# A bias added by a bf16 product over three parts, and loads split by need, in a graph layer on one core

**Profiler page.** The page is one execution under the profiler, slowest core; times in us unless marked ns, Lnnn a source line. Parts: engine busy times, 40 slices in busy tenths (PEclk is TensorE's granted clock), DMA queues, the critical chain, the costliest instruction groups (busy, mean ns, idle before and its releaser), DMA issues. The chain is left out here.

```text
span 1360.0 us, 10213 instructions
## 1 busy us (share of the span) xinstructions
PE 438.0 (32%) x1903; PEld 270.3 (20%) x1903; DVE 799.2 (59%) x1639; ACT 156.2 (11%) x451; POOL 804.9 (59%) x840
## 2 busy tenths in 40 slices
PE   4999774432111121211212121121212112121296
PEld 2555443221011010100101010110101001010175
DVE  6921999965555555555545555555554555556466
ACT  1222222110000000000000000000000000000056
POOL 0000000067777777777777777777777777777574
PEclk9999997665555555555555555555555555555599
DMA  3222110056666666666666666666666666666456
GB/s 94 76 76 75 38 38 19 26 166 209 221 197 222 219 202 229 198 223 206 207 224 209 217 198 222 212 205 224 205 219 202 220 210 202 227 207 216 152 161 197
DMA packets 79706, 240.50 MB, mean 177 GB/s; under 512 B 17821, under 2 KB 24970, under 8 KB 79690
## 3 DMA queue, kind: packets, MB, share of 16 engines
q0 software_dynamic: 39984, 109.24, 28.8%
q1 hardware_dynamic: 39706, 131.09, 26.2%
HBM read 124.30 MB, written 115.95 MB: 177 GB/s over the span
## 5 line engine op out<-in xcount | busy, mean ns | idle before, releaser
L364 POOL DMA_INDIRECT ring<-h_rows,nbr_now x782 | 755.2, 966 | 498.3 <-ACT nbr_now L608 260.4
L895 DVE SCALAR_TENSOR_TENSOR runmax<-runmax,same_now,ring 128x256 f32<-128x256 f32 x782 | 381.3, 488 | 441.0 <-DMA ring<-h_rows,nbr_now 419.4
L512 PE MATMUL tp<-hot_i,hot_p 128*128 128x50 bf16 x782 | 40.9, 218 | 717.2 <-DVE hot_i L872 717.2
L512 PEld LDWEIGHTS tp<-hot_i,hot_p 128*128 128x128 bf16 x782 | 34.8, 119 | 749.3 <-DVE hot_i L872 749.3
L870 DVE TENSOR_TENSOR hot_p<-bp,node_p 128x2176 bf16<-128x2176 f32 x46 | 111.4, 2421 | 4.9 <-issue 4.3
L492 PE MATMUL mm_ps<-w_cat,xt 128*125 128x256 f32 x200 | 102.8, 667 | 23.0 <-ACT xt L417 23.0
L699 DVE TENSOR_TENSOR ring<-ring 128x256 f32<-128x256 f32 (+5 forms) x238 | 106.7, 448 | 3.5
L700 DVE TENSOR_TENSOR ring<-ring 128x256 f32<-128x256 f32 (+5 forms) x238 | 106.1, 446 | 0.0
L417 ACT COPY xt<-xt_ps 128x250 f32<-128x250 f32 x150 | 55.2, 369 | 360.8 <-PE xt_ps L388 313.5
L406 PE MATMUL mm_ps<-w_cat,xt 128*125 128x256 f32 x200 | 94.7, 624 | 0.7 <-ACT xt L417 0.2
L608 ACT COPY nbr_now<-nbr 128x17 int32 (+1 forms) x46 | 9.4, 206 | 541.3 <-DVE runmax L895 540.7
(11 more groups left out here) (109 smaller groups left out, 372.3 us busy)
## 6 DMA issues: line engine op xcount, KB each, us to landing
running_max<-runmax SPq DMA_DIRECT2D x92, 640.0 KB
running_max<-runmax SPq DMA_DIRECT2D x46, 512.0 KB
running_max<-runmax SPq DMA_DIRECT2D x46, 384.0 KB, 3.2
ring<-h_rows,nbr_now POOLq DMA_INDIRECT x782, 3.1
x_again<-in_x SPq DMA_DIRECT2D x50, 125.0 KB
runmax<-in_x SPq DMA_DIRECT2D x10, 560.0 KB
h_rows<-runmax SPq DMA_DIRECT2D x10, 560.0 KB
out_y<-base SPq DMA_DIRECT2D x10, 560.0 KB
```

The source lines that it names most:

```text
L364: pool.indirect_dma_start(ring[:, h * HR + r, :], None, h_dram, bass.IndirectOffsetOnAxis(ap=nbr_now[:, h, r:r + 1], axis=0)).then_inc(s_r ...
L512: ins = pe.matmul(cnt_ps, hot_p[:, h, r, :], hot_i[:, h, r, :], start=False, stop=False, skip_group_check=True)
L895: dve.scalar_tensor_tensor(out=runmax[:, slot, :], in0=runmax[:, slot - 1 if slot else 2 * HR - 1, :], scalar=same_now[:, h, r:r + 1], in1 ...
```

**Timings so far.**

| what | before |
|---|---|
| time, median of 3 runs | 1366.04 us (1363.19 to 1366.04) |
| profiled execution: its own time | 1362.6 us |
| profiled execution: span of the records | 1360.0 us |
| TensorE busy (matmul) | 438.0 us, 32% |
| VectorE busy | 799.2 us, 59% |
| ScalarE busy | 156.2 us, 11% |
| GpSimd busy | 804.9 us, 59% |

**Task.**

```python
neighbors = input_matrix[edge_trg]
neighbors_repr = relu(neighbors @ fc_w + fc_b)
aggregated = segment_max(neighbors_repr, edge_src, num_segments=n_nodes)
aggregated = maximum(aggregated, 0.0)
concat = concatenate([input_matrix, aggregated], axis=1)
x = layernorm(x + concat @ weights_matrix)
```

**Change tried.** The bias is loaded into rows 0, 32 and 64 of a cleared tile of 96 rows. GpSimd splits it into three bf16 parts whose sum is the fp32 value (round, subtract, round the rest, subtract, round), and copies part n into row n * 32 of `bias_parts`, whose other rows are zero. The third product of an h tile becomes one bf16 product of a 96 x 125 tile of ones with the 96 x 256 parts. The load of the constants is split in four, with a semaphore for each use; the bias, fc_w and both first groups of x are loaded ahead of the other weights. The first h tile now waits for the identity, fc_w and the bias parts, no longer for `w_cat`, which the later base tiles await. The copy of the iota to PSUM moves from ScalarE at the start to VectorE after the sort.

```diff
--- before.py
+++ after.py
@@ -60,6 +60,9 @@
 NORM_AFTER = [[], [], [0], [1, 2], [3, 4]]
 EPS = 1e-5
 
+BIAS_ROWS = (0, 32, 64)
+BIAS_K = 96
+
 
 C_ID, C_TRI, C_IOTA, C_SIGN, C_ROW, C_ONE = 0, P, 2 * P, 3 * P, 3 * P + 8, 4 * P
 C_ALL = 5 * P
@@ -89,7 +92,13 @@
         cst = sb("cst", [P, C_ALL], F32)
         w_cat = sb("w_cat", [P, DC, 2 * D], F32)
         w2 = sb("w2", [P, DC, D], F32)
-        bias = sb("bias", [1, D], F32)
+        bias = sb("bias", [BIAS_K, D], F32)
+        bias_head = sb("bias_head", [BIAS_K, D], BF16)
+        bias_rest = sb("bias_rest", [BIAS_K, D], F32)
+        bias_next = sb("bias_next", [BIAS_K, D], BF16)
+        bias_last = sb("bias_last", [BIAS_K, D], BF16)
+        bias_parts = sb("bias_parts", [BIAS_K, D], BF16)
+        ones_b = sb("ones_b", [BIAS_K, NP], BF16)
         x_again = sb("x_again", [P, 2, D], F32)
         xt = sb("xt", [P, 2, DC, P], F32)
         ring = sb("ring", [P, 2 * HR, D], F32)
@@ -163,7 +172,14 @@
         s_src = sem("src_loaded")
         s_dst = sem("dst_loaded")
         s_consts = sem("consts_loaded")
+        s_sign = sem("signs_loaded")
+        s_ident = sem("identity_loaded")
+        s_fcw = sem("fc_weights_loaded")
         s_weights = sem("weights_loaded")
+        s_bias_zero = sem("bias_rows_cleared")
+        s_bias_ld = sem("bias_rows_loaded")
+        s_bias_step = sem("bias_steps")
+        s_bias = sem("bias_parts_ready")
         s_x = [sem(f"x_loaded_{s}") for s in range(2)]
         s_wcat = sem("w_cat_ready")
         s_xt_t = sem("x_transposed")
@@ -263,18 +279,23 @@
         def _(sp):
             sp.dma_start(src_in[0:NP, :], src.rearrange("(p c) -> p c", c=EC)).then_inc(s_src, 16)
             sp.dma_start(dst_in[0:NP, :], dst.rearrange("(p c) -> p c", c=EC)).then_inc(s_dst, 16)
-            sp.dma_start(cst[:, :], consts).then_inc(s_consts, 16)
+            sp.dma_start(cst[:, C_SIGN:C_ROW + 1], consts[:, C_SIGN:C_ROW + 1]).then_inc(s_sign, 16)
+            sp.dma_start(cst[:, C_ID:C_ID + P], consts[:, C_ID:C_ID + P]).then_inc(s_ident, 16)
 
             def load_x(g):
                 for part in PARTS:
                     sp.dma_start(xg[g % 2][part, :, :], x_tiles[part, g * HG:(g + 1) * HG, :]).then_inc(s_x[g % 2], 16)
 
+            sp.wait_ge(s_bias_zero, 1)
+            for row in BIAS_ROWS:
+                sp.dma_start(bias[row:row + 1, :], fc_b.rearrange("(a n) -> a n", a=1)).then_inc(s_bias_ld, 16)
+            sp.dma_start(w_cat[:, :, 0:D], fc_w.rearrange("(c p) n -> p c n", c=DC)).then_inc(s_fcw, 16)
             load_x(0)
-            sp.dma_start(w_cat[:, :, 0:D], fc_w.rearrange("(c p) n -> p c n", c=DC)).then_inc(s_weights, 16)
+            load_x(1)
             sp.dma_start(w_cat[:, :, D:2 * D], wm[0:D, :].rearrange("(c p) n -> p c n", c=DC)).then_inc(s_weights, 16)
             sp.dma_start(w2[:, :, :], wm[D:2 * D, :].rearrange("(c p) n -> p c n", c=DC)).then_inc(s_weights, 16)
-            sp.dma_start(bias[:, :], fc_b.rearrange("(a n) -> a n", a=1)).then_inc(s_weights, 16)
-            load_x(1)
+            sp.dma_start(cst[:, C_TRI:C_SIGN], consts[:, C_TRI:C_SIGN]).then_inc(s_consts, 16)
+            sp.dma_start(cst[:, C_ONE:C_ONE + P], consts[:, C_ONE:C_ONE + P]).then_inc(s_consts, 16)
 
             sp.wait_ge(s_acc, 1)
             for h in range(2):
@@ -345,8 +366,27 @@
         @block.gpsimd
         def _(pool):
 
-            pool.wait_ge(s_consts, 16)
-            pool.wait_ge(s_weights, 64)
+            pool.memset(bias[:, :], 0.0).then_inc(s_bias_zero, 1)
+            pool.memset(bias_parts[:, :], 0.0).then_inc(s_bias_step, 1)
+            pool.memset(ones_b[:, :], 1.0).then_inc(s_bias_step, 1)
+            pool.wait_ge(s_bias_ld, 16 * len(BIAS_ROWS))
+            pool.tensor_copy(bias_head[:, :], bias[:, :]).then_inc(s_bias_step, 1)
+            pool.wait_ge(s_bias_step, 3)
+            pool.tensor_tensor(bias_rest[:, :], bias[:, :], bias_head[:, :], ALU.subtract).then_inc(s_bias_step, 1)
+            pool.wait_ge(s_bias_step, 4)
+            pool.tensor_copy(bias_next[:, :], bias_rest[:, :]).then_inc(s_bias_step, 1)
+            pool.wait_ge(s_bias_step, 5)
+            pool.tensor_tensor(bias_rest[:, :], bias_rest[:, :], bias_next[:, :], ALU.subtract).then_inc(s_bias_step, 1)
+            pool.wait_ge(s_bias_step, 6)
+            pool.tensor_copy(bias_last[:, :], bias_rest[:, :]).then_inc(s_bias_step, 1)
+            pool.wait_ge(s_bias_step, 7)
+            for n, part in enumerate((bias_head, bias_next, bias_last)):
+                row = BIAS_ROWS[n]
+                pool.tensor_copy(bias_parts[row:row + 1, :], part[row:row + 1, :]).then_inc(s_bias, 1)
+                pool.wait_ge(s_bias, n + 1)
+
+            pool.wait_ge(s_ident, 16)
+            pool.wait_ge(s_weights, 32)
             for c in range(DC):
                 diag = w_cat[:, c, D + c * P:D + (c + 1) * P]
                 pool.tensor_tensor(diag, diag, ident, ALU.add)
@@ -404,7 +444,7 @@
                 pe.wait_ge(s_h, g * HG + j + 1)
                 for c in range(DC):
                     pe.matmul(mm_ps[0:NP, slot, 0:D], xt[:, slot, c, 0:NP], w_cat[:, c, 0:D], start=(c == 0), stop=False)
-                pe.matmul(mm_ps[0:NP, slot, 0:D], ones[0:1, 0:NP], bias[0:1, :], start=False, stop=True).then_inc(s_mm, 1)
+                pe.matmul(mm_ps[0:NP, slot, 0:D], ones_b[:, :], bias_parts[:, :], start=False, stop=True).then_inc(s_mm, 1)
 
             turn(*tiles[0])
             for n, tile in enumerate(tiles):
@@ -450,7 +490,9 @@
 
         @block.tensor
         def _(pe):
-            pe.wait_ge(s_wcat, 1)
+            pe.wait_ge(s_ident, 16)
+            pe.wait_ge(s_fcw, 16)
+            pe.wait_ge(s_bias, len(BIAS_ROWS))
             for s in range(2):
                 h_products(pe, group_tiles(s, s))
             with pe.Fori(1, LOOPED // 2) as b:
@@ -495,11 +537,13 @@
 
 
             pe.wait_ge(s_h, 2 + NT)
+            pe.wait_ge(s_wcat, 1)
             for n in range(AHEAD):
                 turn_base(n, n % 2)
                 product_base(n, n % 2)
 
 
+            pe.wait_ge(s_consts, 32)
             pe.wait_ge(s_fix, 1)
             pe.matmul(wrow_ps, ones, w_diag[:, :], start=True, stop=True).then_inc(s_zt, 1)
 
@@ -580,8 +624,6 @@
             act.sem_inc(s_b_copied, 2)
             act.sem_inc(s_base, 2)
             act.sem_inc(s_at_c, 2)
-            act.wait_ge(s_consts, 16)
-            act.copy(iota_ps, cst[:, C_IOTA:C_IOTA + P]).then_inc(s_iota, 1)
             for s in range(2):
                 h_evacuate(act, group_tiles(s, s))
             with act.Fori(1, LOOPED // 2) as b:
@@ -691,7 +733,7 @@
             dve.wait_ge(s_dst, 16)
             dve.tensor_tensor(key_bits[0:NP, 0:EC], key_bits[0:NP, 0:EC], dst_in[0:NP, :], ALU.bitwise_or).then_inc(s_sort, 1)
             dve.wait_ge(s_sort, 3)
-            dve.wait_ge(s_consts, 16)
+            dve.wait_ge(s_sign, 16)
             dve.tensor_scalar(keys[0][:, 0:EC], keys[1][:, 0:EC], cst[:, C_SIGN:C_SIGN + 1], None, ALU.mult).then_inc(s_sort, 1)
 
 
@@ -836,6 +878,7 @@
             def node_rows():
                 link = linked(s_cnt)
 
+                dve.wait_ge(s_consts, 32)
                 dve.wait_ge(s_hot_free, 2 + 2 * BODIES)
                 link(dve.tensor_copy(cnt, cnt_ps))
                 link(dve.tensor_tensor_scan(incl, ones[:, 0:NT], cnt, 0.0, ALU.mult, ALU.add))
@@ -861,6 +904,8 @@
                 link(dve.tensor_tensor(node_at[:, :], last, t_b, ALU.add))
 
 
+            dve.wait_ge(s_consts, 32)
+            dve.tensor_copy(iota_ps, cst[:, C_IOTA:C_IOTA + P]).then_inc(s_iota, 1)
             dve.wait_ge(s_iota, 1)
             dve.wait_ge(s_same, 2)
             def one_hots(i, h):
```

**Outcome.**

| what | before | after |
|---|---|---|
| time, median | 1366.04 us (1363.19 to 1366.80) | 1313.53 us (1313.10 to 1314.15) |
| profiled execution: its own time / span | 1362.6 / 1360.0 us | 1314.15 / 1312.3 us |
| TensorE busy (matmul) | 438.0 us | 345.6 us |
| VectorE busy | 799.2 us | 801.0 us |
| GpSimd busy | 804.9 us | 811.5 us |

A forecast was written before the change was run, and what follows sets the result against it. Until 128 us TensorE was taken to bound the kernel, not the sort; with the tiles ending before the sort, VectorE becomes the limit. Sum: 1366 - 48 + 2 = 1320 us, between 1311 and 1341; about 1340 if the clock stays low.

The forecast's parts named there:

- this wait: Before the sort's next level: VectorE idles 50.6 us because its transposes stand behind thirty h tiles in TensorE's order.
- the tiles would end ahead of the sort: TensorE's prologue: h tiles end near 70 us, before the sort at 78; near 102 us if the clock stays low.
- the shorter product at 25 us: Bias product of each h tile: one bf16 pass, estimated 0.3 us, saves 0.85 us a tile, 25 us over thirty.
- the larger term: TensorE's clock in the h tiles: expected to rise from 1.2 to 2.4 GHz; one chance in five it stays low.
- the one-row product: TensorE's prologue: runs at 1.2 GHz, while the tail, whose stream has no such product, rises to 2.4 GHz.
- a start of the tiles 2 to 4 us later: First h tile: parts' loads go ahead of the bulk, so tiles start 2 to 4 us later, about 22 us.
- the prediction had 7: GpSimd before the first h tile: eight small added steps, estimated at 7 us for the chain.
- The prediction had 46 us: Whole kernel: 48 us saved less 2 us lost, from 1366 to 1320 us.
- thirty tiles of 1.6 us: TensorE's h tiles: about 1.6 us each at the risen clock, thirty in 48 us.
- VectorE resume near 80 us: VectorE after the sort inside the partitions: becomes the limit and resumes near 80 us instead of 128.5.
- 2 us off the gain: VectorE in the sort: about 2 us lost to GpSimd traffic against it.
- The fear that the saved wait would only move: Gather loop's start: set by something other than the sort, such as last h stores; 1366 us, same-time chance 0.03.

**Why the prediction was right.**

**The main cause.** Thirty h tiles stand ahead of the sort's first transposes in TensorE's order. They ended at 126 us before and end at 65 us now, and the sort, which needs TensorE at 77 us, no longer waits for them: VectorE's idle time of 50.6 us in front of its first step across partitions is gone. Everything behind hangs on the sort, so the first gather starts at 229.3 us instead of 279.3 us. The prediction named this wait, and that the tiles would end ahead of the sort; both held.

**The cause of the shorter tiles: the new bias product, by its length and by TensorE's clock.** With the one-row fp32 product the four records of x @ fc_w took 1.91 or 2.07 us up to the thirtieth tile, while TensorE was busy 45.77 us of the 46.00 us from 80 to 126. With the new product they take 1.03 or 1.13 us from the third tile on, so TensorE went from 1.2 to 2.4 GHz: the first short x records start at 24.51 us, 5.8 us after the first transpose. A tile costs 1.2 us instead of 3.46, plus waits for x at some group ends.

The row of busy time before, from 80 to 126 us (start and end, length, then busy us of PE, PEld, DVE, ACT and POOL, the clock, the DMA share, GB/s):

```profile
80.00:126.00 46.00, 45.77 (x103) 25.34 (x102) 0.00 (x0) 9.34 (x25) 0.00 (x0) 1.00 0.19 56
```

It prints a granted clock of 1.00, and the lengths of the records show that this was not so. The Trainium skill ("TensorE: Matmul & The Clock Gate", section "What's actually happening") says that the clock is low by default and is released by how busy the engine has been. The rise after agrees; the 46 us before, busy for 99.5% by the records and low, do not if busy means that records run, and there the measurement decides.

That the higher clock is enough without a bf16 product is shown by one run: with the fp32 product kept at two records but spread over 96 rows, the thirty tiles ended near 69 us and the kernel took 1314.1 us. That product is shorter than the old one too, but only by 0.28 us at the low clock (0.86 us to the next transpose against 1.14), some 8 us over thirty tiles, where 57 went.

That the clock had to rise for the gain is not shown. The new product is also much shorter (0.22 us to the next transpose at the low clock, against 1.14 us). Each of the two can be priced alone from rows, as an estimate. A whole tile with the new product at the low clock took 2.33 us in the first tiles after (from 21.93 to 24.26):

```profile
21.93 0.63 PE L428 MATMUL xt_ps<-cst,runmax 125*128 125x125 f32 x2
22.34 1.91 PE L446 MATMUL mm_ps<-w_cat,xt 128*125 128x256 f32 x4
24.05 0.41 PE L447 MATMUL mm_ps<-bias_parts,ones_b 96*125 96x256 bf16 x1
24.26 0.41 PE L428 MATMUL xt_ps<-cst,runmax 125*128 125x125 f32 x2
24.51 1.03 PE L446 MATMUL mm_ps<-w_cat,xt 128*125 128x256 f32 x4
```

Thirty of these, with the 0.11 us of waits in a mean tile of before, would end near 92 us instead of 126: the shorter product alone would bring some 34 of the 50 us. A whole tile with the old product at the high clock stands in the trace of before, behind the sort's transposes, and took 1.85 us (from 216.13 to 217.98):

```profile
215.51 0.69 PE L407 MATMUL mm_ps<-bias,cst 1*125 1x256 f32 x2
216.13 0.43 PE L388 MATMUL xt_ps<-cst,runmax 125*128 125x125 f32 x2
216.40 1.03 PE L406 MATMUL mm_ps<-w_cat,xt 128*125 128x256 f32 x4
217.98 1.13 PE L406 MATMUL mm_ps<-w_cat,xt 128*125 128x256 f32 x4
```

Thirty of these with the same waits would end near 78 us, about when the sort is ready: the clock alone would bring some 48 of the 50 us. So the two overlap, and what is left for the second depends on which is taken first. The prediction put the shorter product at 25 us and called the clock the larger term; taken alone, the product comes out larger than it said, and the clock is the larger of the two. No run had thirty tiles of either kind, so this split stays an estimate.

**What held it low.** The prediction put it to the one-row product. That is too coarse, and only in part resolved. In the thirty tiles the clock rose with a bf16 product of one row (1.22 and then 1.03 us for the x records, 1312.4 us, with two of the three parts of the bias left out) and with a fp32 product of 96 rows. Only the fp32 product of one row, which holds 1.14 us of each 3.46 us tile, went with a low clock there, and it did so with the new loads as well (1364.8 us, ratio 1.0). Either more rows or a bf16 product ended it; the 96 rows were not needed for the time. But the old product does not always hold the clock low: the four rows just shown have it in the stream. Between the levels of the sort, where up to three tiles follow a level's transposes, x records of 1.03 or 1.13 us stand in three of seven such groups before, and in five of seven with the old product and the new loads. What in the old tiles counts against the clock is not shown.

**The loads.** The prediction gave them no gain, only a start of the tiles 2 to 4 us later. With the new loads and the old product the time was that of before (1364.8 us, ratio 0.9987 to 1.0013); with the old loads and the new product it was 1314.2 us. The first tile starts at 18.7 us after, as it did before (19.0), since GpSimd's chain fits in the time saved by not waiting for all weights. The timeline of GpSimd after:

```profile
12.80 0.39 POOL L373 CAST bias_head<-bias 96x256 bf16<-96x256 f32 x1 [11.36 <-DMA bias<-in_fc_b]
13.28 0.87 POOL L375 TENSOR_TENSOR bias_rest<-bias,bias_head 96x256 f32<-96x256 f32 x1
...
17.91 0.62 POOL L385 COPY bias_parts<-bias_last 1x256 bf16<-1x256 bf16 x1
18.68 1.34 POOL L392 TENSOR_TENSOR w_cat<-w_cat,cst 128x128 f32<-128x128 f32 x2
```

The eight steps that make the parts take 5.7 us (12.80 to 18.53); the prediction had 7. The two adds of the identity, which stood ahead of the first tile before, now run beside it.

**Sizes.** The prediction had 46 us, the medians give 52.5, and the two profiled spans 47.7. It had thirty tiles of 1.6 us, and they took 46.2 us, 1.54 each. That is in part luck: a tile by itself takes 1.2 us, and the rest is waits for x and the first two tiles at the low clock, which the prediction did not count. It had VectorE resume near 80 us instead of 128.5, and took 2 us off the gain for GpSimd's work beside VectorE. VectorE resumed at 78.36 us, so this alone gave 50.1 us, with GpSimd's work already in it; the 2 us were too much. VectorE's own steps show that work. Before and after, at the start of the sort:

```profile
14.46 0.58 DVE L699 TENSOR_TENSOR ring<-ring 128x400 f32<-128x400 f32 x1
14.95 0.57 DVE L700 TENSOR_TENSOR ring<-ring 128x400 f32<-128x400 f32 x1
```

```profile
13.65 0.92 DVE L741 TENSOR_TENSOR ring<-ring 128x400 f32<-128x400 f32 x1
14.50 0.76 DVE L742 TENSOR_TENSOR ring<-ring 128x400 f32<-128x400 f32 x1
```

A step beside GpSimd's chain takes up to 0.92 us instead of 0.58, but only some ten are touched. From the landing of dst to the end of the steps inside partitions VectorE took 65.4 us before and 66.7 us after: 1.2 us lost, and 0.75 us won back because dst landed earlier (11.74 instead of 12.49 us). The loop gave back 2.1 us of the 50.0 us at the first gather; one profile of each kernel does not show whether that belongs to the change. The medians lie further apart than the two profiled executions because of which executions these are: by their own times they are 48.5 us apart (1362.6 and 1314.15 us), the one before 3.4 us under its median and the one after 0.6 us above its own. The runs of before spread over 4.9 us.

**The fear that the saved wait would only move**, because something other than the sort, such as the last stores of h, sets the start of the gather loop, did not come true. The seven levels of the sort took as long as before, from their first step to the decode of the keys 149.5 us (128.49 to 278.00) against 149.6 us (78.36 to 228.00). The first gather waited for ScalarE's copy of its indices in both kernels, not for a store of h. TensorE now has slack ahead of the sort.

**What to carry to other kernels.**

When one engine idles in the profile behind another that is 99% busy, compare the records of the busy one with the same shape elsewhere in the trace: here 1.91 against 1.03 us for the same four records told that it ran at the lower of its two clocks, though the clock that the page printed did not. A bias added by a fp32 product with one row cost 1.14 us of a 3.46 us tile, and the clock stayed low through the thirty tiles that had it; spreading it over many rows or making it a single bf16 product each mended that. Where two effects shorten the same stretch, price each alone: here either would have brought most of the gain, by estimate. And ask how far the gain reaches: here it ended where the sort was ready, so a start 6 us later, or tiles that ended 4 us later, cost nothing.

**What the runs showed of the hardware.**

- Two forms of the bias product that each have one trait of the old one (one row, or fp32 in two records) let TensorE's clock rise within its first three tiles. With the form that has both, it stayed at 1.2 GHz for 107 us, 106.6 of them busy by the records; later, behind transposes of the sort, it rose with that form too (the product 0.69 instead of 1.21 us, the x records 1.03 instead of 1.91, from 215.51 us before).
- A product of one row cost more than the same product of 96 rows. At the low clock the fp32 product took 1.14 us to the next transpose with one row (21.31 to 22.45) and 0.86 us with 96 rows (21.63 to 22.49); the bf16 one took 0.40 us with one row (21.63 to 22.03) and 0.22 us with 96 (21.71 to 21.93). With one row its weight load starts together with its product (120.69 us for both, with the one-row fp32 product put back); with 96 rows it starts 0.42 us ahead of it (21.29 against 21.71 us in the kernel after).
- A GpSimd copy of one row of 256 bf16 values took 0.62 us, as long as two of the three casts of 96 such rows; the third cast took 0.39 us.
